# Two partitions' rows of a gather fetched row by row on SyncE and ScalarE

**Profiler page.** The page is one execution under the profiler, slowest core; times in us unless marked ns, Lnnn a source line. Parts: engine busy times, 40 slices in busy tenths (PEclk is TensorE's granted clock), DMA queues, the critical chain, the costliest instruction groups (busy, mean ns, idle before and its releaser), DMA issues.

```text
span 10900.5 us, 142599 instructions
## 1 busy us (share of the span) xinstructions
PE 7238.8 (66%) x40894; PEld 5908.5 (54%) x40894; DVE 4707.8 (43%) x10760; ACT 1489.3 (14%) x2477; POOL 7601.9 (70%) x7855
## 2 busy tenths in 40 slices
PE   6788888878888888778889883444444443333334
PEld 3555555557777777667777772444444433333333
DVE  5555555565555555545555556333333341110012
ACT  3111111131111111422222222000000000000000
POOL 0777777757777777377777770777777757777775
PEclk9666666678888888889999996555555555555555
DMA  6222222222222223346666653111111121111112
GB/s 242 62 62 62 62 61 61 62 70 75 76 75 76 76 74 79 89 146 190 191 188 195 192 189 100 53 53 53 53 53 53 53 57 53 53 53 53 53 53 64
DMA packets 663435, 971.26 MB, mean 89 GB/s; under 512 B 275916, under 2 KB 470796, under 8 KB 663150
## 3 DMA queue, kind: packets, MB, share of 16 engines
q0 software_dynamic: 251008, 515.91, 16.1%
q1 hardware_dynamic: 412224, 453.38, 14.3%
q10 hardware_dynamic: 144, 1.32, 0.0%
HBM read 729.64 MB, written 240.34 MB: 89 GB/s over the span
## 4 chain that ended last, share of the span: by engine, by line
POOL 50%; issue 21%; PE 16%; DMA 6%; DVE 5%; DVEq 1%; POOLq 1%; ACT 1%; ACTq 0%; SPq 0%
POOL WORK L597 45%; PE BANK L1536 5%; POOL cells L557 5%; DMA WORK<-tab,IDX 3%; PE BANK L1680 3%; PE BANK L1668 2%; PE BANK L1658 1%; PE BANK L1650 1%; DMA cells<-WORK,IDX 1%; PE BANK L1490 1%; PE BANK L1491 1%; DMA tab<-WORK 1%; PE BANK L1505 1%; DMA A<-cells 1%; DVE A L1223 0%
## 5 line engine op out<-in xcount | busy, mean ns | idle before, releaser
L597 POOL DMA_INDIRECT WORK<-tab,IDX x6272 | 5993.0, 956 | 2275.9 <-issue 2170.1
L1536 PE MATMUL BANK<-WORK 128*128 128x80 f32 x9408 | 2069.6, 411 | 2477.6 <-DMA WORK<-tab,IDX 2477.5
L1536 PEld LDWEIGHTS BANK<-WORK 128*128 128x128 f32 x9408 | 1957.5, 317 | 2712.1 <-issue 2221.9
L557 POOL DMA_INDIRECT cells<-WORK,IDX x1568 | 1551.4, 989 | 503.2 <-issue 464.8
L977 DVE TENSOR_TENSOR A<-A,BANK 128x80 f32 x784 | 185.3, 236 | 2670.1 <-PE BANK L1536 2562.0
L1610 PEld LDWEIGHTS BANK<-WORK 128*128 128x128 f32 x6272 | 844.2, 211 | 486.5 <-DVE WORK L1163 321.4
L1610 PE MATMUL BANK<-WORK 128*128 128x80 f32 x6272 | 845.2, 293 | 239.1 <-DVE WORK L1163 236.4
L1589 PE MATMUL BANK<-B2S,ONES 128*128 128x128 bf16 x3136 | 711.9, 227 | 0.0
L1668 PE MATMUL BANK<-A 80*128 80x128 f32 x3136 | 478.2, 300 | 269.6 <-DVE A L1223 269.6
L1658 PEld LDWEIGHTS BANK<-R,A 128*128 128x128 f32 x3136 | 527.3, 199 | 227.9 <-issue 211.1
L1598 PE MATMUL BANK<-R,WORK 128*128 128x128 f32 x3136 | 618.7, 322 | 0.0
(11 more groups left out here) (220 smaller groups left out, 8986.6 us busy)
## 6 DMA issues: line engine op xcount, KB each, us to landing
A<-cells SPq DMA_DIRECT2D x140, 975.0 KB
WORK<-tab,IDX POOLq DMA_INDIRECT x6272, 2.5
A<-in_rbf SPq DMA_DIRECT2D x196, 512.0 KB
tab<-WORK SPq DMA_DIRECT2D x100, 512.0 KB, 2.6
cells<-WORK SPq DMA_DIRECT2D x50, 780.0 KB
A<-drow_d SPq DMA_DIRECT2D x196, 160.0 KB
tab<-WORK SPq DMA_DIRECT2D x100, 256.0 KB, 2.3
cells<-WORK,IDX POOLq DMA_INDIRECT x1568
```

The lines of the kernel that those rows point to most:

```text
L557: pool.indirect_dma_start(cells, bass.IndirectOffsetOnAxis(IDX[:, j // 2, c:c + 1], 0), ring2[:, j, t, :], None).then_inc(rows_out[j], 16)
L597: pool.indirect_dma_start(ring[:, j, t, :], None, tabs[p], bass.IndirectOffsetOnAxis(IDX[:, j // 2, c:c + 1], 0))\
L1536: last = mm(BANK[4 + j % 2][:, 0:W], ring[:, j, t, :], sel[:, j % 2, t, :], start=(t == 0), stop=(t == GT - 1))
```

**Timings so far.**

- time before, median of 3 runs: 10911.08 us (10898.07 to 10917.42)
- the profiled execution: 10902.62 us, span 10900.5 us
- GpSimd busy: 7601.9 us (70%)
- TensorE busy, matmuls: 7238.8 us (66%)
- VectorE busy: 4707.8 us (43%)
- ScalarE busy: 1489.3 us (14%)
- chain that ended last, share of GpSimd: 50%, and 21% issue

**Reference program.**

```python
def _graph_conv(h, src, dst, norm_src, norm_dst, W, b):
    m = (h * norm_src[:, None])[src]
    agg = jnp.zeros_like(h).at[dst].add(m)
    agg = agg * norm_dst[:, None]
    return jax.nn.relu(agg @ W + b)
h = _graph_conv(features, src, dst, norm_src, norm_dst, W1, b1) + features
h = _graph_conv(h, src, dst, norm_src, norm_dst, W2, b2) + features
```

**Change tried.** In passes 3 and 4 the indirect DMA of GpSimd covers partitions 0 to 125. The row of partition 127 is fetched by SyncE and that of partition 126 by ScalarE: for each tile the engine loads the index from `IDX` into a register and issues one DMA of one row with that address. TensorE waits for a semaphore that counts these rows as well. Passes 0 and 1 keep 128 partitions. Some semaphores of the setup are merged to make room for the new ones, and SyncE and ScalarE wait for the table's stores ahead of each of the two passes.

```diff
+        own_rows = [sem(f"own_rows{j}") for j in range(IG)]
...
+        def rows_before(p, n, nr):
+
+            return 2 * 16 * GT * ((p - 3) * ITS * nr + n)
+
+        def one_partition(eng, p, h, n, q, landed, nr):
+
+            eng.wait_ge(idx_in[h], 16 * (GATHER.index(p) * ITS * nr + n + 1))
+            apart(eng)
+            for j in (2 * h, 2 * h + 1):
+                eng.wait_ge(aggs[p], 4 * n + j + 1)
+                apart(eng)
+                for t in range(GT):
+                    c = GT * (j % 2) + t
+                    row = eng.value_load(IDX[q:q + 1, h, c:c + 1], min_val=0, max_val=NP - 1)
+                    eng.dma_start(ring[q:q + 1, j, t, :], tabs[p][ds(row, 1), :]).then_inc(landed[j], 16)
...
                         for h in range(2):
                             load_indices(p, h, i, n)
+                            if p in (3, 4):
+                                one_partition(sp, p, h, n, P - 1, own_rows, nr)
...
             store_rows(3, tabs[3])
+            for s in range(2):
+                sp.wait_ge(row_out[s], stored(4, s))
             index_pass(3)
             store_rows(4, tabs[4])
+            for s in range(2):
+                sp.wait_ge(row_out[s], stored(5, s))
             index_pass(4)
...
+                            parts = P if p < 3 else P - 2
                             for t in range(GT):
                                 c = GT * (j % 2) + t
-                                pool.indirect_dma_start(ring[:, j, t, :], None, tabs[p],
-                                                        bass.IndirectOffsetOnAxis(IDX[:, j // 2, c:c + 1], 0))\
+                                pool.indirect_dma_start(ring[0:parts, j, t, :], None, tabs[p],
+                                                        bass.IndirectOffsetOnAxis(IDX[0:parts, j // 2, c:c + 1], 0))\
                                     .then_inc(rows_in[p][j], 16)
...
             for p in (3, 4):
+                for s in range(2):
+                    act.wait_ge(row_out[s], stored(p + 1, s))
+                with act.Fori(0, nr) as r:
+                    with act.Fori(0, ITS) as i:
+                        for h in range(2):
+                            one_partition(act, p, h, r * ITS + i, P - 2, own_rows, nr)
                 act.wait_ge(acc_done[p], 2 + GROUPS * nr)
...
                             pe.wait_ge(rows_in[p][j], 16 * GT * (n + 1))
+                            if p in (3, 4):
+                                pe.wait_ge(own_rows[j], rows_before(p, n + 1, nr))
```

More of the change, by code:

```diff
@@ L224, in gnn_kernel @@
         s_dst, s_src, s_typ = sem("s_dst"), sem("s_src"), sem("s_typ")
-        s_ewt, s_dsts = sem("s_ewt"), sem("s_dsts")
+        s_ewt = sem("s_ewt")
         s_idxc, s_idx0 = sem("s_idxc"), sem("s_idx0")
         chain = sem("chain")
-        s_gmin, s_gall, s_dmax, s_dall, s_nr = (sem(n) for n in ("s_gmin", "s_gall", "s_dmax", "s_dall", "s_nr"))
+        s_part, s_all, s_nr = (sem(n) for n in ("s_part", "s_all", "s_nr"))
         s_cmm, s_cok, s_ew = sem("s_cmm"), sem("s_cok"), sem("s_ew")
@@ L467, in _ @@
                 sp.wait_ge(row_out[s], stored(3, s))
-            sp.dma_start(dsts_i, dst).then_inc(s_dsts, 16)
+            sp.dma_start(dsts_i, dst).then_inc(s_dst, 16)
             nq = scatter_rounds(sp)
@@ L530, in _ @@
         def _(pool):
[L531 to L534, removed]
+            pool.wait_ge(s_part, 1)
+            pool.partition_all_reduce(base, gmin, P, MAX).then_inc(s_all, 1)
+            pool.wait_ge(s_part, 2)
+            pool.partition_all_reduce(dmax[:, 1:2], dmax[:, 0:1], P, MAX).then_inc(s_all, 1)
             nr = rounds(pool)
@@ L795, in _ @@
             v.tensor_reduce(gmin, DREL[:, :].rearrange("p (g t) -> p g t", t=GT), AX.X, ALU.min, negate=True)\
-             .then_inc(s_gmin, 1)
-            v.wait_ge(s_gall, 1)
+             .then_inc(s_part, 1)
+            v.wait_ge(s_all, 1)
             step(v.tensor_scalar(base, base, -1.0, None, ALU.mult))
@@ L802, in _ @@
             step(v.tensor_copy(ADDR[:, :], ADDR0[:, :]))
-            v.tensor_reduce(dmax[:, 0:1], DREL[:, :], AX.X, ALU.max).then_inc(s_dmax, 1)
-            v.wait_ge(s_dall, 1)
+            v.tensor_reduce(dmax[:, 0:1], DREL[:, :], AX.X, ALU.max).then_inc(s_part, 1)
+            v.wait_ge(s_all, 2)
             v.wait_ge(s_early, 16)
@@ L1214, in _ @@
             step(v.tensor_scalar(wanted, IOB[:, :], float(P), None, ALU.subtract))
-            v.wait_ge(s_dsts, 16)
+            v.wait_ge(s_dst, 32)
             split_bits(dsts_i, dpart_i, dst_bits)
```

**Estimate beforehand.** The prediction took GpSimd's gathers to bound the last two passes before and after, with SyncE and ScalarE keeping up; 10911 us less 110 us for the smaller gather gave about 10800 us, range 10520 to 11700 us.

**After the run.** The kernel now needs 4.7% more time.

| | before | after |
|---|---|---|
| median | 10914.25 us (10898.07 to 10928.22, 4 runs) | 11422.76 us (11415.29 to 11433.85, 4 runs) |
| the profiled span | 10900.5 us | 11432.0 us |
| GpSimd busy, last passes' gather (median of one) | 0.944 us | 0.986 us |

The ratio is 1.0467, 95% interval 1.0453 to 1.048: the change costs 508 us. The windows up to 6500 us show the same work in both traces; the time is lost in the two passes that were changed.

A forecast was written before the change was run, and what follows sets the result against it.

The forecast's parts named there:

- the queue time of a row fetched by its index: Passes 3 and 4, SyncE: issue plus a register load put at 0.2 to 0.4 us, 0.7 to 0.9 us a row.
- the sign of what the smaller gather does: GpSimd's gather in passes 3 and 4: two rows fewer were to make it cheaper, about 110 us in all.
- What bounds the kernel before: Last two passes: GpSimd sets the pace, a gather every 1.24 to 1.25 us, 3136 gathers about 3920 us; TensorE waits.
- The gather of 126 rows: GpSimd, last two passes: saves 15 ns if per row, up to 0.12 us if by DMA engines, or nothing; taken 35 ns.
- The budget of the two engines: Per two groups, 20.0 us: SyncE can afford 1.06 us a row, ScalarE 1.25 us; both keep up, narrowly.
- The index load: SyncE, before its 16 rows: loading indices and waiting takes 3 us, 0.33 us issue plus a landing like the gather's 2.5 us.
- The way to the other side: SyncE at 1.3 us a row needs 23.8 us per two groups and binds, kernel near 11650 us; chance of slower 0.40.
- Nothing else of the change costs: TensorE in the last two passes: waits for one more semaphore, which has then passed; no time was added for it.

**Why the prediction was wrong.**

It forecast 10800 us, faster. The change took 11422.76 us, 4.67% more than before. Two terms failed: the queue time of a row fetched by its index, which makes the loss, and the sign of what the smaller gather does.

**Main cause.** Fetching a row by its index costs SyncE 1.25 us and ScalarE 1.38 us of their queues, and each has 16 rows to fetch in the time of two groups of gathers (16 gathers), 20.0 us. ScalarE needs 16 x 1.38 = 22.1 us and about half a microsecond for its loops; SyncE, with the load of the indices, needs 22.55 us from one load to the next. Two groups took 22.64 us where they had taken 19.96 us, and (22.64 - 19.96) x 196 pairs of groups = 525 us is the loss, 508 us measured. With the gather put back to 128 rows and the fetches kept, their rows written to a spare buffer, the kernel took 11411.71 us against 10893.31 us before. With the gather of 126 rows and the same number of fetches from fixed rows, without any register load, it took 11042.31 us against 10907.81 us. So it is the fetches, and in them the indices.

**What bounds the kernel before: right.** The prediction had the last passes paced by GpSimd, one gather every 1.25 us. A gather dearer by 0.044 us with no row fetched moved the kernel from 10893.31 to 11035.76 us, 142 us for 3136 gathers, as the count asks (138 us).

**The gather of 126 rows: wrong in sign.** The prediction put the saving between nothing and 120 ns a gather and took 35 ns, 110 us in all. The gather costs 43 ns more: 0.944 us became 0.987, and 0.979 at 120 rows, 0.923 at 112. Without any row fetch this alone makes the kernel 1.3% slower, so the forecast of a faster kernel would have failed even if SyncE and ScalarE had kept up. The prediction named a dearer gather as a way to a slower kernel, without a price. It had thought of how the rows divide over DMA engines, and took fewer engines for less work. The packets of the trace show the division. One gather of 128 rows made 16 packets of 4096 bytes, eight rows each; one of 126 made 14 of 4096 and 14 of 512, which is nine rows for each of 14 engines. The Trainium skill, page "DMA: Bandwidth & Descriptors", section "Why a DMA increments its semaphore by 16 and not by 1", says that a DMA is spread over the largest number of engines up to 16 that divides the slowest dimension of both its sides, here the rows, with an exception for some direct copies. The trace agrees: 14 packets of eight rows at 126 rows, 15 at 120, and 16 of seven rows at 112. Why GpSimd then works longer is open; nine rows on an engine are not the reason, since the gather of 120 rows has eight.

**The budget of the two engines: right in form, missed on the size of a row.** This is the step whose failure makes the loss. The prediction set 1.06 us a row as what SyncE could afford and 1.25 us for ScalarE. It then put a row at 0.7 to 0.9 us: 0.52 us between issues, and 0.2 to 0.4 us for the register load, for which it gave no row of the trace. The load took 0.50 us on SyncE and 0.49 on ScalarE. Arithmetic and range check, another 0.17 us, were in no term. Preparing the address takes 0.07 us and the gaps between all these 0.2 us; the 0.52 us between two issues covered only part of that. And the issue was taken from SyncE: on ScalarE a DMA with an address from a register takes 0.47 us where SyncE takes 0.26. With the gather dearer but the fetches free of registers the loss is 1.2%, with them 4.7%.

Most of this could be read before the change. In an earlier pass of the kernel before, SyncE already loads a register from a tile (`ADDR`) and later issues a DMA with it (durations in ns, min/median/max; the last line is the same load in the trace after the change):

```profile
L492 SPq FUSED_REGOPS  x392: 46/104/183, 4497.8 to 6495.3; - x196
L492 SPq TENSOR_LOAD <-ADDR x196: 262/271/459, 4497.9 to 6495.0; - x196
L497 SPq DMA_DIRECT2D A<-tab x196: 317/328/591, 4499.8 to 6502.4; - x196
L511 SPq TENSOR_LOAD <-ADDR x196: 263/271/517, 4499.1 to 6498.9; - x196
```

A load of 0.27 us, 0.15 to 0.18 us of arithmetic behind it (the longer of its two `FUSED_REGOPS`), 0.33 us of issue and, as in the change, 0.09 us for range check and address and 0.2 us of gaps make an estimated 1.05 us a row, with nothing left of SyncE's 1.06 us. What these rows would not have told is that the same kind of load takes 0.50 us in the changed passes. It is not the engine alone: in the trace after the change SyncE's loads from `ADDR` still take 0.27 us. The load from `ADDR` reads partition 0, the new one partition 127; whether that is the reason was not tried.

The Trainium skill, page "Perfetto Trace Analysis", section "DMA Optimizations", says that balancing DMAs over the engines that can issue them may help where making descriptors is the bottleneck. Here GpSimd was that bottleneck and the move did not help, since a gather of 128 rows takes it 1.25 us and a single row takes ScalarE 1.38 us.

**The index load: put too high.** It was put at 3 us from issue to landing. With SyncE's rows alone the chain of waits has 1.55 to 2.13 us from its issue to its landing. From the issue to the issue of SyncE's first row passed 2.7 to 3.2 us, because the first register load and its arithmetic stand in between. This error made SyncE's budget look tighter than it was; it is no part of the loss.

**The way to the other side: named, for one engine of two.** At 1.3 us a row SyncE was to need 23.8 us for two groups and the kernel 11650 us. SyncE's row is 1.25 us, its round 22.55 us. But ScalarE, thought safe for having no index load, was too slow as well: with SyncE's rows left out the kernel still took 11416.97 us, and with ScalarE's left out 11392.82 us, on the chip where it took 10893.31 us before.

**Nothing else of the change costs.** The same number of DMAs from fixed rows, with the same waits of TensorE, took 11042.31 us, within 0.1% in its ratio of the kernel that fetched no rows at all. And that kernel, which kept the merged semaphores and the added waits for the table's stores, lost 142 us, of which the dearer gather explains 138.

**What to carry to other kernels.**

Before work is moved onto an idle engine, its cost there must be summed as that engine's queue runs it, register loads, address arithmetic and issue, one after the other, and held against the pace of the loop: an engine that shows 13% busy can have a full queue, because none of this counts as busy. Look first for the same sequence of instructions elsewhere in the trace, and still allow for another duration: here one kind of register load took 0.27 us in one pass and 0.50 us in another. When two new chains are about as long, the chain of waits names one of them; cost each by itself before undoing one.

**What the runs showed of the hardware.**

- One register load from partition 126 or 127 of `IDX` took 0.485 us (ScalarE) or 0.502 us (SyncE) in the queue, and the arithmetic on it started only after its end. SyncE's loads from partition 0 of `ADDR`, in the same trace, took 0.271 us; why is open.
- ScalarE's one-row DMA took 0.470 us with an address from a register and 0.274 us with a fixed one; SyncE's took 0.258 and 0.252 us. Why ScalarE alone pays for the register was not tried.
- GpSimd's gather hardly got cheaper with fewer rows: 0.944 us for 128 and 0.923 us for 112. The two counts that 16 does not divide were dearer than 128: 0.979 us for 120, 0.987 us for 126.
